# Graph network kernel: first sweep without a loop, clears spread over three steps, first layer ahead of the counts

**Profiler page.** The page is one execution under the profiler, slowest core; times in us unless marked ns, Lnnn a source line. Parts: engine busy times, 40 slices in busy tenths (PEclk is TensorE's granted clock), DMA queues, the critical chain, the costliest instruction groups (busy, mean ns, idle before and its releaser), DMA issues.

```text
span 1705.9 us, 44927 instructions
## 1 busy us (share of the span) xinstructions
PE 1540.7 (90%) x12636; PEld 1423.3 (83%) x12636; DVE 1368.0 (80%) x3810; ACT 954.1 (56%) x1412; POOL 1208.1 (71%) x1201
## 2 busy tenths in 40 slices
PE   4389898989899876999999999999999999999995
PEld 3268787878788865999999999889999899999985
DVE  9988677777779365888888888888888888888887
ACT  3245545555565565666666655556565556555654
POOL 5577777766767327777777777777777777777772
PEclk9999999999999986999999999999999999999998
DMA  3133333333333157676666666666666666666774
GB/s 121 39 97 116 102 101 101 99 106 95 105 103 113 38 162 193 185 190 189 181 184 181 182 184 179 179 188 183 179 180 178 181 182 187 180 179 180 184 193 119
DMA packets 176696, 256.68 MB, mean 150 GB/s; under 512 B 80278, under 2 KB 91213, under 8 KB 176476
## 3 DMA queue, kind: packets, MB, share of 16 engines
q0 software_dynamic: 50240, 129.44, 28.2%
q1 hardware_dynamic: 123100, 124.61, 25.9%
q10 hardware_dynamic: 3264, 1.64, 0.3%
HBM read 232.76 MB, written 22.79 MB: 150 GB/s over the span
## 4 chain that ended last, share of the span: by engine, by line
PE 40%; POOL 30%; issue 13%; DVE 7%; ACT 4%; DMA 1%; DVEq 1%; POOLq 1%; SPq 1%; ACTq 0%
POOL arena L781 27%; PE bank L1079 19%; PE bank L1087 7%; PE bank L1061 5%; PE bank L1117 3%; POOL arena L791 3%; PE bank L1063 2%; DVE arena L1317 2%; ACT count L925 2%; PE bank L1109 2%; PE bank L1212 1%; DVE count L1486 1%; ACT nodes L943 1%; DVEq L1454 1%; DVE xsplit L1448 1%
## 5 line engine op out<-in xcount | busy, mean ns | idle before, releaser
L781 POOL DMA_INDIRECT arena<-kv_d,idx x808 | 796.9, 986 | 276.6 <-issue 272.4
L1079 PEld LDWEIGHTS bank<-w,hid 128*128 128x128 f32 x6464 | 782.1, 192 | 32.1 <-issue 8.3
L1079 PE MATMUL bank<-w,hid 128*128 128x128 f32 x6464 | 790.7, 276 | 4.9 <-ACT bank L881 4.9
L897 ACT ACTIVATE hid<-bank,b 128x512 f32<-128x512 f32 x808 | 496.2, 681 | 249.4 <-PE bank L1063 237.8
L791 POOL DMA_INDIRECT arena<-xs_d,idx x358 | 351.6, 982 | 148.7 <-issue 125.3
L1061 PE MATMUL bank<-xsplit,w_hi 128*128 128x512 f32 x808 | 348.4, 442 | 49.8 <-DVE xsplit L1448 25.9
L1448 DVE TENSOR_TENSOR xsplit<-xraw,xsplit 64x256 fp32r<-64x256 f32 x808 | 287.9, 413 | 7.8 <-issue 1.2
L889 ACT ACTIVATE xsplit<-xraw 64x1024 fp32r<-64x1024 f32 x202 | 211.9, 1050 | 84.9 <-DMA xraw<-in_sph_t 71.7
L1061 PEld LDWEIGHTS bank<-xsplit,w_hi 128*128 128x128 f32 x808 | 156.8, 194 | 82.8 <-ACT hid L897 30.0
L1087 PE MATMUL bank<-onehot,late 128*128 128x126 f32 x1616 | 213.8, 280 | 5.6 <-DVE late L1702 3.6
L1087 PEld LDWEIGHTS bank<-onehot,late 128*128 128x128 f32 x1616 | 192.2, 192 | 7.8 <-DVE late L1702 5.5
(11 more groups left out here) (159 smaller groups left out, 1368.0 us busy)
## 6 DMA issues: line engine op xcount, KB each, us to landing
xraw<-in_rad_t SPq DMA_DIRECT2D x207, 128.0 KB
xraw<-in_sph_t SPq DMA_DIRECT2D x414, 64.0 KB
late<-relrow_d SPq DMA_DIRECT2D x103, 256.0 KB
w_sb<-w_d SPq DMA_DIRECT2D x52, 256.0 KB
w_d<-w_sb SPq DMA_DIRECT2D x51, 256.0 KB
arena<-kv_d,idx POOLq DMA_INDIRECT x808
arena<-xs_d,idx POOLq DMA_INDIRECT x358
qwin<-q_d SPq DMA_DIRECT2D x101, 31.5 KB
```

What stands on the lines that cost most here:

```text
L781: pool.indirect_dma_start(gath[:, k, t * width:(t + 1) * width], None, table, bass.IndirectOffsetOnAxis(ap=idx[:, pair.slot(4), j * TILES ...
L897: act.activation(hid[:, s.slot(2), c, :], hid_ps[s.sub(4, c, 4 * s.total).slot(len(hid_ps))][:, :], ACT.Silu, bias=b0[:, c:c + 1]).then_in ...
L1079: mm = pe.matmul(w_ps[:, t * D:(t + 1) * D], hid[:, b, c, t * P:(t + 1) * P], w1[:, c, :], start=False, stop=(c == 3), skip_group_check=True)
```

**Starting point.**

| what | value |
|---|---|
| time, median of 3 runs | 1711.28 us (1710.13 to 1714.37) |
| span of the profiled execution | 1705.9 us |
| TensorE busy | 1540.7 us, 90% |
| VectorE busy | 1368.0 us, 80% |
| GpSimd busy | 1208.1 us, 71% |
| ScalarE busy | 954.1 us, 56% |
| gathers of the first sweep (L791) | 358, 982 ns each, first at 87.7 us, last at 567.1 us |
| pause between two gathers | 0.30 us |
| clear of one slot (L925) | 21 times, median 2525 ns |
| matmuls of a product (L1117) | first at 167.2 us, last at 589.4 us |
| first layer of one step on TensorE (L1061, L1063) | from 358.09 to 359.76 us |

**Computes.**

```python
# layer 0: deg counts src, norm = deg^-1/2[src] * deg^-1/2[dst]
out0 = segment_sum(norm[:, None] * (x @ weight)[src], dst) + bias
x = layernorm(x + out0)
# layer 1: two MLPs give a weight of 128 for every edge
w_ij = silu(edge64 @ rad_w0 + rad_b0) @ rad_w1 + rad_b1 + silu(edge32 @ sph_w0 + sph_b0) @ sph_w1 + sph_b1
alpha = (q[dst] * w_ij * k[src]).sum(head) / sqrt(16) * edge_weight
out1 = segment_sum(alpha * v[src], dst) / 16
x = layernorm(x + out1)
```

**Change tried.** The loop of the first sweep is gone on all engines: the 51 steps stand in a row, with step numbers known when the program is built. A product's three clears no longer follow it together: the first stays in the product's step, the second goes to the next step, the third to the one after; of the last product only the one slot that needs it is cleared. And TensorE computes the next step's first layer ahead of the step's first counting batch, where it stood between the first and the second. The first layer of step s + 1 needs only what step s - 1 left (its features split, the banks read).

```diff
@@ -29,7 +29,6 @@
 AVG_NEIGHBORS = 16.0
 UNROLL = 4
 FIRST, LAST = 3, 2
-UNROLL1, LAST1 = 8, 8
 UNROLL2, LAST2 = 4, 4
 CHUNK = 4
 LO = P
@@ -154,7 +153,9 @@
     KEYS = NB * NARROW
     LEN = 2 * SPAN_BATCHES
     PRODUCTS = -(-COUNTED // (SPANS * SPAN_BATCHES))
-    assert UNROLL1 == CLOSE and 2 * SPANS * SPAN_BATCHES == 9 * CLOSE and PRODUCTS == (UNITS - 2) // CLOSE + 1
+    assert 2 * SPANS * SPAN_BATCHES == 9 * CLOSE and PRODUCTS == (UNITS - 2) // CLOSE + 1
+    OPEN = -(-(COUNTED - (PRODUCTS - 1) * SPANS * SPAN_BATCHES) // SPAN_BATCHES)
+    CLEARS = (PRODUCTS - 1) * SPANS + OPEN
     MLPS2 = G - UNITS
     DEG_COLS = 18
     DEG_STEPS = -(-COLS // DEG_COLS)
@@ -432,8 +433,10 @@
 
             return eng.value_load(passes_i[0:1, sweep - 1:sweep], min_val=1, max_val=(WINDOWS1, WINDOWS2)[sweep - 1])
 
-        def steps1(eng, step, p):
-            run_steps(eng, UNITS, step, p, UNROLL1, LAST1)
+        def steps1(step, p):
+
+            for c in range(UNITS):
+                step(Step(c, p=p, total=UNITS))
 
         def steps2(eng, step, p):
             run_steps(eng, UNITS, step, p, UNROLL2, LAST2)
@@ -555,7 +558,7 @@
             sp.wait_ge(s_pre, PRE.passes)
             n_pass1, n_pass2 = passes(sp, 1), passes(sp, 2)
             with sp.Fori(0, n_pass1) as p:
-                steps1(sp, sweep1, p)
+                steps1(sweep1, p)
                 sp.wait_ge(s_acc1, p * UNITS + UNITS)
                 sp.sem_inc(s_sp_pass, 1)
                 sp.wait_ge(s_again[0], p + 1)
@@ -809,7 +812,7 @@
 
             with pool.Fori(0, n_pass1) as p:
                 pool.wait_ge(s_pass1, p * PASS1 + PASS1)
-                steps1(pool, sweep1, p)
+                steps1(sweep1, p)
                 pool.wait_ge(s_acc1, p * UNITS + UNITS)
                 start_over(s_gath1, [16 * (TILES - j) * len(range(b, UNITS, RING1)) + (16 if j and b == (UNITS - 1) % RING1 else 0)
                                      for b in range(RING1) for j in range(2)], s_again[0])
@@ -909,8 +912,7 @@
 
             def sweep1(s):
                 activate(s, mlp1)
-                if product(s):
-                    clear_counts(product(s))
+                clear_counts(s)
                 act.wait_ge(mlp1.s_w, s.tick + 1)
                 if not s.before(2):
                     act.wait_ge(s_wstore[s.slot(2)], ((s - 2).round(2) + 1) * 16)
@@ -919,13 +921,16 @@
                     act.wait_ge(s_wcopy, s.tick + 1)
                     seed_bias(w1_ps[0][:, :], mlp1)
 
-            def clear_counts(k):
-                act.wait_ge(s_span, k.tick + 1)
-                for j in range(SPANS):
-                    act.activation(counts[:, j, :, :], counts[:, j, :, :].bitcast(F32), ACT.Copy, scale=0.0).then_inc(s_zero, 1)
+            def clear_counts(s):
+
+                for j in reversed(range(SPANS)):
+                    k = product(s - j) if s.c >= j else None
+                    if k and (j < OPEN or not k.is_last()):
+                        act.wait_ge(s_span, k.tick + 1)
+                        act.activation(counts[:, j, :, :], counts[:, j, :, :].bitcast(F32), ACT.Copy, scale=0.0).then_inc(s_zero, 1)
 
             with act.Fori(0, n_pass1) as p:
-                steps1(act, sweep1, p)
+                steps1(sweep1, p)
                 for j in range(2):
                     act.wait_ge(s_wstore[j], (p + 1) * 16 * ((UNITS + 1 - j) // 2))
                 act.wait_ge(s_acc1, p * UNITS + UNITS)
@@ -1124,10 +1129,11 @@
                     layer1(s, mlp1)
                 if s.is_last():
                     pe.wait_ge(s_acc1, s.tick)
+                    pe.wait_ge(s_zero, s.p * CLEARS + CLEARS - OPEN)
                     sum_spans((s.p + 1) * COUNTED)
                 else:
+                    layer1(s + 1, mlp1)
                     count_batch(own[0])
-                    layer1(s + 1, mlp1)
                     if product(s):
                         pe.wait_ge(s_acc1, s.tick)
                         sum_spans(own[0].tick)
@@ -1141,7 +1147,7 @@
                     count_batch(batch)
 
             with pe.Fori(0, n_pass1) as p:
-                steps1(pe, sweep1, p)
+                steps1(sweep1, p)
                 pe.wait_ge(s_acc1, p * UNITS + UNITS)
                 pe.wait_ge(s_again[0], p + 1)
                 pe.wait_ge(s_wide, (p * PRODUCTS + PRODUCTS) * SPANS)
@@ -1481,7 +1487,7 @@
                 if not batch.before(1):
                     dve.wait_ge(s_add, batch.tick)
                 if batch.c % SPAN_BATCHES == 0 and not span.before(SPANS):
-                    dve.wait_ge(s_zero, (span - SPANS).tick + 1)
+                    dve.wait_ge(s_zero, span.p * CLEARS + span.c - SPANS + 1)
                 here = counts[:, span.slot(SPANS), :, ds(offset, NARROW)]
                 dve.tensor_tensor(here, here.bitcast(F32), count_ps[batch.slot(2)][:, 0:KEYS].rearrange("p (h w) -> p h w", h=NB),
                                   ALU.add).then_inc(s_add, 1)
@@ -1551,9 +1557,9 @@
             dve.wait_ge(s_cast, CAST.all)
             with dve.Fori(0, n_pass1) as p:
                 start_pass1(p)
-                steps1(dve, sweep1, p)
+                steps1(sweep1, p)
                 dve.wait_ge(s_wide, (p * PRODUCTS + PRODUCTS) * SPANS)
-                dve.wait_ge(s_zero, (p * PRODUCTS + PRODUCTS) * SPANS)
+                dve.wait_ge(s_zero, p * CLEARS + CLEARS)
 
             v_off = pre(dve.memset(off[:, :], 0.0))
             v = pre(dve.tensor_scalar(base_f[:, :], base_f[:, :], small[:, 3:4], None, ALU.mult))
```

**After the run.** The edit saved 1.2% of the run time.

The changed kernel took 1690.53 us (median of 4 runs, 1685.36 to 1693.61), beside 1710.86 us for the kernel before: the ratio is 0.988, with a 95% interval of 0.9864 to 0.9896, so 20 us came off. 30 us had been forecast.

The account below looks back on a forecast made before the run. In the first sweep TensorE was taken as busiest, VectorE close behind, with time lost at the loop's branches. Gains 22 + 3 + 3.5 + 1.5 = 30 us off 1711.3 gave 1681 us, 8 in 10 between 1672 and 1692.

Parts of the forecast that it names:

- four gains: First sweep and just behind it: branches 22 us, spread clears 3, wait behind the sweep 3.5, first layer ahead of counts 1.5.
- No stall from the code's length: First sweep: the forty steps of the loop, written straight, run at full clock without stall like the eight straight ones.
- The branches, 22 us: First sweep's loop: five turns have four back-branches at 5.4 us each, 22 us, nearly all on the path.
- The order, 1.5 us: First sweep: first layer, about 1.7 us, ahead of counting batches lets VectorE catch up but delays its first batch; net 1.5 us.
- the clears, 3 us: First sweep: spread clears take ScalarE's block away from the second layer's seed, 4.9 us of TensorE waits; 3 us taken.
- the tail, 3.5 us: Behind the first sweep: last product needs one clear, not three; VectorE's 3.8 us wait goes, gaining 3.5 us.
- The floor: First sweep: GpSimd's seven gathers a step at 1.26 us each, 70.4 us per eight steps against 73.31, limit further gain.

**Why the prediction came near and was still 10 us off.**

**The main cause of the outcome.** The first sweep ended 26.8 us earlier, most of it because the stops at its four back-branches no longer hold up TensorE, and the second sweep, untouched, gave back about 9 us of it because its loop on VectorE came to lie elsewhere in the program. With 61 instructions that compute nothing put in, so that this loop lay as before, the changed kernel took 1678.1 us, 0.983 of the kernel before; without them 1690.5 us, 0.988. The same fault put into the kernel before, by 67 such instructions, cost it 11 us (1721.6 us, ratio 1.0066). The forecast was 1681 us; its range, 1672 to 1692 us, held by 1.5 us, with a cost inside it that the forecast did not know of.

**The step that failed: the sum ended with the first sweep.** The forecast added four gains there and behind it and took over the remaining 1,100 us unchanged. Its sum was right up to that point: 30 us forecast, and the second sweep's first gather came at 604.5 us in place of 634.8, 30.3 us earlier. Then VectorE stopped for 3.0 to 3.9 us at each of ten back-branches of the second sweep, where it had not stopped before, and TensorE waited 31.5 us for it. Not all of that was a loss, since 21.8 us of other waits, for the silu, went away at the same time; TensorE's idle time in the sweep rose from 29.5 to 33.6 us. The other half is busy time, 4.4 us more, and goes with the clock: after six of the stops TensorE was granted 1.2 GHz for 3.4 or 6.8 us, 27 us in all. In the kernel before with the fault put in it was 51 us in all, and the busy time rose by 12.7 us. The changed kernel's runs spread over 8 us (1685 to 1694), those with the lower mean clock (0.973 against 0.980) being the longer ones. The profiled run was the fastest, which is why its span shows 22 us and the median 20.

**No stall from the code's length.** The forecast said that the straight steps would run at full clock and without a stall, like the eight that the old kernel had, and they do: eight steps take 72.2 to 72.7 us everywhere, at a clock of 1.00. It asked only what the longer code does to itself, and not where it puts the code behind it. The Trainium skill (Runtime: NRT & Kernel Launch, Instruction fetch mechanics) says that a taken branch to code that is no longer loaded stalls for its fetch. The traces agree: five 8 KB packets of instructions in every turn of the loop that stopped, none in the turns of the one that did not. The same section of the Trainium skill counts 512 instructions for most engines, above the 312 of the loop, so by it the loop could have stayed loaded in either place. Nor does counting blocks of 128 instructions explain it: by the starts in the built program the loop touches four of them in the place where it stayed loaded (97 past a multiple of 128) and three where it did not (36 past). That the place decides is shown, in both kernels; what about the place does is open, since only these two were tried.

**The branches, 22 us: the size was right, but it did not belong to them alone.** With the straight steps alone the kernel gained 23 us. But with the loop kept, and only the first layer ahead of the counts, it gained 17 us. The forecast gave that reordering 1.5 us, as what it adds once the branches are gone; what it does by itself, which is to take away most of the branches' cost, the forecast did not see. VectorE still stands 3.1 to 3.6 us at each (4.1 to 4.3 before), but TensorE has 1.7 us of work that doesn't need it, its waits for counts fall from 27.1 to 12.2 us, and of four low-clock stretches one is left. Either part takes the same cost away, so the two do not add: order, clears and the shorter tail together gained 23 us with the loop in place, the straight steps alone 23 us, everything 29.6 us with the second loop in its place.

**The order, 1.5 us, the clears, 3 us, and the tail, 3.5 us.** On top of the straight steps these three brought 6.5 us (ratios 0.9865 and 0.9827, whose intervals just touch), against 8 forecast. The waits that the forecast named did go: with the straight steps alone TensorE waited 12.0 us for counts and 4.9 us, in six waits, for the second layer's seed (the bias that ScalarE writes ahead of it), and in the changed kernel, with its second loop put back or not, neither is among its waits any more. But its wait for gathered rows rose from 6.3 to 16.8 us (with the loop put back), so products came 1 us closer and not more. The tail came as forecast: from the end of the last product to the next sweep's first gather it was 41.5 us in place of 45.0. Set against the reordering alone, clears and tail together brought about 6 us (ratios 0.9864 and 0.9898, whose intervals just overlap), against 6.5 forecast. No run had the clears alone. One small wait is new: TensorE's last product waits 3.4 us for the third clear of the one before, which the forecast did not see.

**The floor.** The forecast named GpSimd's gathers as the limit, at 1.26 us each, 70.4 us for eight steps. That is the usual distance and not the average: 982 ns each and pauses of 0.30 us make 1.28 already. After the change they took 1.29 us on average, 358 from 87.8 to 551.2 us, so 72.5 us, which is where the products came. With one of seven gathers a step left out, they came 70.1 us apart, with TensorE busy all the time, and the one run took 1657.3 us.

**What to carry to other kernels.**

When a change makes code longer or shorter, look at every loop behind it: compare idle time without a releaser just after its back-branches, and the packets of the instruction queues, before and after. A loop that ran without stops may be in a favourable place only, and a few instructions that do nothing, put where their engine waits anyway, can move it back. When two engines work in turns and one stops, give the other independent work just there before removing the stop: here exchanging two lines brought three quarters of what writing out 51 steps did. And don't add the gains of two edits that remove the same wait.

**What the runs showed of the hardware that was not expected.**

- A loop of 312 VectorE instructions ran ten back-branches without a single instruction packet in one place of the program, and with five packets of 8 KB and a stop of 3.0 to 3.9 us a turn in another, 67 instructions on (or, in the other kernel, 61 back).
- VectorE's loop of 621 instructions in the first sweep was loaded again in each turn, seven packets on that queue a turn, in the kernel before and in the variants that keep it.
- A stop of TensorE of 3.7 us was followed by 3.4 us at 1.2 GHz, one of 3.3 us by 6.8 us; of ten stops of 2.9 to 3.7 us, six were followed by such a stretch in one run, and not the six longest. In the kernel before with its second loop moved it was ten of ten.
